# Cross-attention and quantised FFN: ScalarE's order of magnitudes in the product peak laid out by a table, five gate buffers, four chunks on VectorE alone

**Profile.** The page is one execution under the profiler, slowest core; times in us unless marked ns, Lnnn a source line. Parts: engine busy times, 40 slices in busy tenths (PEclk is TensorE's granted clock), DMA queues, the critical chain, the costliest instruction groups (busy, mean ns, idle before and its releaser), DMA issues.

```text
span 1639.4 us, 23437 instructions
## 1 busy us (share of the span) xinstructions
PE 1465.0 (89%) x8595; PEld 681.2 (42%) x8595; DVE 1229.0 (75%) x2214; ACT 999.7 (61%) x1326; POOL 347.9 (21%) x601
## 2 busy tenths in 40 slices
PE   3899999999999999987999999999999303999997
PEld 1344444444444444433544444444444101444443
DVE  5788989899899889995765654699998988354441
ACT  5677868676767676653333332799969987243340
POOL 3252545454544544451000000000000000000000
PEclk9999999999999999997999999999999756999999
DMA  5222223232323212335445443688733778244532
GB/s 211 73 84 102 69 76 123 82 113 89 117 82 119 80 61 77 116 130 205 167 180 187 174 186 122 244 295 290 287 142 122 283 279 348 90 168 154 183 139 96
DMA packets 96627, 251.71 MB, mean 154 GB/s; under 512 B 13440, under 2 KB 38400, under 8 KB 93056
## 3 DMA queue, kind: packets, MB, share of 16 engines
q1 hardware_dynamic: 95552, 249.42, 42.3%
q10 hardware_dynamic: 960, 0.79, 0.1%
HBM read 139.79 MB, written 84.93 MB: 137 GB/s over the span
## 4 chain that ended last, share of the span: by engine, by line
PE 37%; issue 8%; ACT 6%; DVE 1%; DMA 1%; SPq 0%; POOLq 0%; POOL 0%; ACTq 0%; DVEq 0%
PE f_bank L1097 21%; PE f_bank L1727 15%; ACT f_gq L1376 3%; ACT f_stage L1357 1%; ACT f_size L1383 1%; PE f_bank L1692 1%; DMA f_res<-scratch_x 1%; ACT f_sig L1369 0%; DVE f_res L1663 0%; DVE f_gq L1588 0%; DVE f_xp L1508 0%; DVE f_xi L1502 0%; DVE f_oi L1646 0%; ACT f_xp L1344 0%; DVE f_peak_u L1525 0%
## 5 line engine op out<-in xcount | busy, mean ns | idle before, releaser
L1727 PE MATMUL f_bank<-f_w_up_down,f_op 128*128 128x512 f16 x1152 | 251.2, 381 | 95.0 <-DVE f_op L1656 95.0
L821 DVE CUSTOM_DVE_ANT_0 a_sc<-a_sc,a_causal 128x512 f32<-128x512 f32 (+3 forms) x512 | 238.8, 512 | 35.3 <-PE a_sc L952 34.1
L1097 PE MATMUL f_bank<-f_xp,f_w_gate 128*128 128x512 f16 x1152 | 254.2, 382 | 7.5 <-DVE f_xp L1508 7.5
L1097 PE MATMUL f_bank<-f_xp,f_w_up_down 128*128 128x512 f16 x1152 | 249.5, 379 | 2.7 <-ACT f_stage L1357 2.7
L1357 ACT ACTIVATE f_stage<-f_bank 128x512 f32<-128x512 f32 x192 | 108.0, 593 | 198.9 <-PE f_bank L1097 185.5
L735 ACT ACTIVATE a_pt<-a_sct 128x512 f32<-128x512 f32 x320 | 178.8, 593 | 67.8 <-PE a_sct L974 65.1
L1727 PEld LDWEIGHTS f_bank<-f_w_up_down,f_op 128*128 128x128 f16 x1152 | 113.2, 98 | 233.0 <-issue 98.7
L629 POOL TENSOR_SCALAR_AFFINE_SELECT a_pt<-a_pt 128x256 f32<-128x256 f32 (+1 forms) x320 | 137.0, 446 | 171.7 <-ACT a_pt L735 171.2
L1097 PEld LDWEIGHTS f_bank<-f_xp,f_w_gate 128*128 128x128 f16 x1152 | 113.2, 98 | 141.9 <-issue 8.9
L1097 PEld LDWEIGHTS f_bank<-f_xp,f_w_up_down 128*128 128x128 f16 x1152 | 112.4, 98 | 139.7 <-ACT f_stage L1357 3.1
L1331 POOL PARTITION_ALL_REDUCE f_scalars<-f_scalars x4 | 1.4, 351 | 610.0 <-DVE f_scalars L1484 610.0
(11 more groups left out here) (172 smaller groups left out, 2381.9 us busy)
## 6 DMA issues: line engine op xcount, KB each, us to landing
f_u<-scratch_u_raw SPq DMA_DIRECT2D x62, 768.0 KB, 6.0
scratch_g_raw<-f_stage SPq DMA_DIRECT2D x32, 768.0 KB, 3.3
f_raw<-scratch_g_raw SPq DMA_DIRECT2D x32, 768.0 KB, 4.7
scratch_u_raw<-f_stage SPq DMA_DIRECT2D x32, 768.0 KB, 3.7
a_ks<-a_qkp SPq DMA_DIRECT2D x186, 64.0 KB, 2.1
a_qs<-a_qkp SPq DMA_DIRECT2D x186, 64.0 KB, 2.1
f_wraw<-in_wf SPq DMA_DIRECT2D x36, 256.0 KB, 4.6
a_ct<-in_ctxT SPq DMA_DIRECT2D x8, 1024.0 KB, 9.2
```

The lines of the kernel that those rows point to most:

```text
L821: last = dve.tensor_tensor_reduce(bank[:, col:col + w], bank[:, col:col + w], causal[:, S - w:], 1.0, LOWEST, ALU.add, ALU.max, accum_out= ...
L1097: last = pe.matmul(bank, left(a, c), right(z, c), start=n == 0, stop=n == 3 * chunks - 1)
L1727: last = pe.matmul(bank[:, (i * ST + st) % 8].rearrange("p (r n) -> p r n", r=C), op[:, c, a, j, cols], w_down[:, rows_of, z, ic % C, :], ...
```

**Starting point.**

- median of 3 runs: 1641.16 us (1639.28 to 1641.92)
- profiled execution, its own time / its span: 1641.12 / 1639.4 us
- TensorE busy: 1465.0 us, 89%
- VectorE busy: 1229.0 us, 75%
- ScalarE busy: 999.7 us, 61%
- TensorE idle before the down projection's matmuls (L1727): 95.0 us
- first matmul of the down projection: 1378.35 us
- granted TensorE clock, mean: 0.956

**Reference program.**

```python
def act_qdq(x):
    qmax = 2.0 ** (ACT_BITS - 1) - 1.0
    scale = jnp.maximum(jnp.max(jnp.abs(x)) / qmax, 1e-12)
    return jnp.clip(jnp.round(x / scale), -qmax - 1.0, qmax) * scale
...
x = act_qdq(x)
up = act_qdq(x @ lpbq_dequant(w_up).T)
gate = act_qdq(x @ lpbq_dequant(w_gate).T)
sig = fixed_qdq_u16(jax.nn.sigmoid(gate))
gate = act_qdq(gate * sig)
o = act_qdq(gate * up)
return o @ lpbq_dequant(w_down).T
```

**Change tried.**

`PEAK_ON_DVE` goes from five chunks to four (10, 14, 19, 25), so ScalarE makes 28 `uq` and 20 `fq` in place of 27 and 19. `fq` gets a fifth buffer, for which the `uq` buffers move up by 3 KB. The order on ScalarE, which followed from a rule in the loop, is now read from a table: `SIZES_IN_FRONT[a]` says how many `fq` go ahead of the a-th `uq`.

```diff
--- before.py
+++ after.py
@@ -1048,7 +1048,7 @@
 
 PEAK_CHUNKS = (*range(8), 30, 31, *range(8, 30))
 LOADED = tuple(k for k in range(N) if PEAK_CHUNKS[k] < N - 2)
-U_BUFS, UQ_BUFS, FQ_BUFS = 5, 3, 4
+U_BUFS, UQ_BUFS, FQ_BUFS = 5, 3, 5
 
 W_DOWN_AT = (0, 1, 2)
 
@@ -1062,9 +1062,11 @@
 
 
 PEAK_PRE = tuple(k for k in range(N) if GATE_OF_PEAK[k] in KEPT)
-PEAK_ON_DVE = (10, 14, 19, 24, 29)
+PEAK_ON_DVE = (10, 14, 19, 25)
 PEAK_ON_ACT = tuple(k for k in range(N) if k not in PEAK_ON_DVE)
 PEAK_SIZES = tuple(k for k in PEAK_ON_ACT if k not in PEAK_PRE)
+
+SIZES_IN_FRONT = (1, 0, 1, 0, 0, 1, 0, 0, 0, 0, 1, 2, 1, 1, 1, 1, 1, 1, 0, 1, 1, 1, 1, 0, 1, 1, 0, 2)
 
 
 GATE_CHUNKS = tuple((k % 2, k // 2) for k in range(2 * CH)) + tuple((n // CH, n % CH) for n in range(2 * CH, N))
@@ -1165,7 +1167,7 @@
         sigq = at(202, "sigq", [P, CW], U16)
         keep = at(120, "keep", [P, len(KEPT), CW], U16)
         u = [at(kb, f"u{k}", [P, CW], F32) for k, kb in enumerate((172, 178, 154, 144, 184))]
-        uq = [at(108 + 3 * k, f"uq{k}", [P, CW], I16) for k in range(UQ_BUFS)]
+        uq = [at(111 + 3 * k, f"uq{k}", [P, CW], I16) for k in range(UQ_BUFS)]
         uq_down = [at(kb, f"uq_down{kb}", [P, CW], I16) for kb in (150, 160, 163)]
         fq = [at(96 + 3 * k, f"fq{k}", [P, CW], I16) for k in range(FQ_BUFS)]
         sigx = [at(196 + 3 * k, f"sigx{k}", [P, CW], U16) for k in range(2)]
@@ -1437,16 +1439,12 @@
                     act.activation(uq[a % UQ_BUFS][:], staged_or_loaded(PEAK_ON_ACT[a]), ACT.Abs,
                                    scale=table[:, U_INV:U_INV + 1]).then_inc(s_uq, 1)
 
-                sizes = 1
-                for a in range(sizes):
-                    peak_size(a)
-                act.wait_ge(s_set, U_SET)
                 for a in range(len(PEAK_ON_ACT)):
+                    for m in range(SIZES_IN_FRONT[a]):
+                        peak_size(sum(SIZES_IN_FRONT[:a]) + m)
+                    if a == 0:
+                        act.wait_ge(s_set, U_SET)
                     peak_integers(a)
-                    free = sizes < FQ_BUFS or PEAK_SIZES[sizes - FQ_BUFS] < PEAK_ON_ACT[a]
-                    if a >= 2 and sizes < len(PEAK_SIZES) and free:
-                        peak_size(sizes)
-                        sizes += 1
 
                 def up_integers(n):
                     if n >= UQ_BUFS:
```

**Estimate beforehand.** The product-peak stage, paced by VectorE and ScalarE in turns, was taken to set the end: 2.8 us less work plus 9.9 us of waits, less 0.5 us for late chunks, gains 12.2 us, giving 1629.0 us, range 1626.5 to 1634.5.

**Outcome.** New time over old: 0.9923, so faster.

| | before | after |
|---|---|---|
| median | 1641.54 us (1639.28 to 1643.92, 4 runs) | 1628.63 us (1625.49 to 1629.13, 4 runs) |
| ratio after / before | | 0.9923, 95% interval 0.9911 to 0.9935 |
| profiled execution, its own time / its span | 1641.12 / 1639.4 us | 1625.49 / 1623.8 us |
| TensorE idle before the down projection | 95.0 us | 82.9 us |
| first product to last maximum taken | 79.04 us | 66.88 us |

The kernel became faster: (1 - 0.9923) x 1641.5 = 12.6 us, by the interval 10.7 to 14.6 us. The ratios of the experiments are to that median, and against it the kernel after is 1639.69 - 1628.63 = 11.1 us shorter.

What follows compares the result with a forecast made beforehand.

Steps and rivals of the forecast that it cites:

- the stage sets the end: Product-peak stage, before the down projection: TensorE stands still, so every microsecond cut there comes off the end.
- less work lies on VectorE: VectorE in the product-peak stage: 28 products and four solo chunks make 65.9 us of work, 2.8 us less.
- the recurring waits end: VectorE's 1.1 and 1.5 us waits for up magnitudes vanish, about 0.5 us staying near the end; counted as 9.9 us.
- the sum of 12.2 us: Gain forecast for the product-peak stage: 2.8 + 9.9 = 12.7 us, less 0.5 us for late up chunks at the start.
- ScalarE keeps some magnitudes ahead of VectorE in each solo chunk: ScalarE under the table, five fq and three uq: stays ahead in solo chunks, so the 1.1 and 1.5 us waits vanish.
- The strongest rival in the prediction: Late loads stall ScalarE some 1.5 us in ten chunks, 15 us against 12.7 gained; about 1643.5 us; slower given 0.02.

**Why the prediction was right.**

The kernel became faster, 1641.54 to 1628.63 us, in the main because ScalarE no longer stands at a gate magnitude without a free buffer while VectorE waits for the up magnitude behind it: VectorE's waits for up magnitudes fell from 10.2 to 1.5 us. A solo chunk below is one that VectorE works alone, in three instructions; the stage runs from VectorE's first product to the reduction over all chunks.

1. That the stage sets the end. The prediction said that TensorE stands still while the peak of the products is taken, so that what is cut there comes off the end. TensorE's idle time ahead of the down projection fell from 95.0 to 82.9 us, 12.1 us; the stage from first product to last maximum fell from 79.04 to 66.88 us, 12.2 us; the kernel by 12.6 us (10.7 to 14.6). What follows took 265.1 us before and 264.3 us after.

2. That less work lies on VectorE. One of five solo chunks, 4.51 us each, becomes a product, one each 1.68 us (from 1317.95 us to the next instruction at 1319.63 in the trace after): 2.8 us. VectorE's busy time fell by 1229.0 - 1226.3 = 2.7 us.

3. That the recurring waits end. VectorE's waits for up magnitudes fell by 10.2 - 1.5 = 8.7 us. The other 0.6 us of 12.16 - 2.8 = 9.3 us stands beside the rows of waits: 0.17 us ahead of the product at 1302.14 us in the kernel before, and about 0.08 us at each of the six waits that went, which the rows count only from the end of the instruction that reads the last maximum out.

That the sum of 12.2 us met the 12.16 us of the stage within 0.1 us is partly luck. It took each product as 1.71 us and so had 65.9 us of work left for VectorE, where 28 products of 1.68 us and four solo chunks of 4.51 us are 65.1 us: 0.8 us too much. For waits it meant to leave 0.5 us near the end and 0.5 us for late loads, and by a slip (10.2 us less 0.5 us taken as 9.9 us, where it is 9.7 us) its sum holds 0.8 us. What came was 0.95 us near the end, 0.58 us at the start, behind a fifth load that was 0.60 us late, and 0.2 us beside these two rows: 0.9 us too little. The forecast of 1629.0 us also lies closer to the 1628.63 us measured than two medians of the kernel before lie to each other (1641.54 us in four runs, 1639.69 us in twenty others).

4. That by the new table ScalarE keeps some magnitudes ahead of VectorE in each solo chunk. This was the prediction's mechanism, and it came: during the solo chunk from 1319.63 us ScalarE makes gate, up and gate magnitude without a gap. Which part of the change does it the prediction left open, and the runs settle it. The main cause of the gain is the order on ScalarE. With the old rule put back and everything else kept (five gate buffers, four solo chunks), the stage took 77.38 us and the kernel 1638.24 us: of the 12.2 us only 1.7 were left. With the order alone changed in the kernel before, each gate magnitude directly in front of its up magnitude, with four gate buffers and five solo chunks, the stage took 70.81 us, 8.2 us less, and the kernel 1630.87 us, beside 1639.69 us of the kernel before (9.2 us less by the ratio). The mechanism is a queue in which the wrong entry stands first. ScalarE works in program order. The rule put a gate magnitude out whenever one of the gate buffers, used in turn, was free by the order, so it held them nearly full; when VectorE spent 4.5 us on a chunk of its own, no buffer came back, ScalarE stood at a gate magnitude for up to 2.5 us, and the up magnitude behind it, whose buffer was free, was what VectorE waited for next, 1.1 and 1.5 us at a time, 10.2 us in all. The Trainium skill, page "TensorE: Matmul & The Clock Gate", section "Architectural detail: the array is 16× 32×32, not 1× 128×128", says that ScalarE and VectorE take their queues strictly first in, first out; the trace agrees: in the run with the rule the up magnitude started at 1321.07 us, right behind the waiting gate magnitude of 1319.67 us, though its buffer was free by 1313.4 us.

5. The fifth gate buffer is no cause by itself. With the rule and four solo chunks the stage took 77.38 us with four gate buffers and with five. It is needed by this table: with four buffers under it the stage took 72.14 us and the kernel 1634.03 us, 5.3 us of the stage's 12.2. The row that names the shortage, 10.7 us of ScalarE waiting for a product to free a gate buffer, reads as a call for more buffers; under the old order a fifth buffer left it as it was (10.7 us with four and 10.5 us with five, beside four solo chunks), while another order with the same four left no wait for a gate buffer, and one of 2.1 us for an up buffer at the start.

6. The strongest rival in the prediction, ScalarE stalled by late loads at each solo chunk, did not come. In the middle of the stage no wait for a load is shown; the only one is 0.60 us, for the fifth load. A pair of magnitudes still costs ScalarE 2.84 us, the pace it would take if it were alone. The Trainium skill, page "ScalarE: Activation LUTs", section "What ACT_TABLE_LOAD costs", gives an activation with immediate scale and bias as 186 ns and 0.833 ns an element, 93 ns more for a pointer operand, with an overlap of about 93 ns back to back. By that the two magnitudes of 1536 elements are estimated at 1.47 and 1.56 us; the trace agrees with 1.47 and 1.56 us, and has the next start 1.38 and 1.46 us later.

Left open: how much the move from five to four solo chunks brings under an order without waits. Under the rule it brought 1.7 us of the stage; beside the table it was not run. The stage with the table, five gate buffers and four solo chunks is 70.81 - 66.88 = 3.9 us shorter than with the order alone changed; how that divides among the table's own order, the fifth buffer and the solo chunks was not run either.

**What to carry to other kernels.**

When one in-order engine fills two rings of buffers for the same consumer, filling one ring as far as it goes blocks the engine at the consumer's first long step, and the entry that the consumer needs next waits behind it. Before adding a buffer, look at what stands behind the instruction that waits and whether that one could have run: here the same four buffers in another order removed 8.2 us of a 79 us stage, and a fifth buffer in the old order, beside four solo chunks, none. Such a stage can be stepped from four durations in the trace (an up magnitude, a gate magnitude, a product, a solo chunk), with the waits on buffers. Done ahead of the runs, that gave 77.3 us for the old rule with five buffers, 71.9 us for the table with four, 70.0 us for the order alone and 77.3 us for the four solo chunks alone; measured were 77.38, 72.14, 70.81 and 77.38 us.

**What had not been expected of the hardware.**

The loads of the down projection's weights were slower to land in the denser stage: three loads of 1 MB took a median of 8.7 us from issue to landing before, 12.5 us after, and 10.1 us with the order alone changed. In the kernel after, the link moved 347 and 380 GB/s in the first two slices behind the first of them and 409 to 438 GB/s in those that follow. That the loads of up chunks beside them are the cause was not tested. It cost nothing here: the first matmul of the down projection came 4.05 or 4.06 us after the reduction over all chunks in each of the six kernels (1359.50 to 1363.56 us in the one after).
